# One gather in 64 of a graph kernel's layers moved from POOL to single-row DMAs on SP

### What does this kernel compute?

```python
h = jnp.maximum(_layernorm(x), 0.0)
x = x + gat(h, W, a, edges)                  # softmax over each node's edges
h = jnp.maximum(_layernorm(x), 0.0)
# graph convolution on h, row = src, col = dst
deg = segment_sum(ones, col); dinv = rsqrt(deg)
norm = (dinv[row] * dinv[col])[:, None]
for k in range(5):
    agg = segment_sum(h[row] * norm, col, num_segments=N_NODES)
    h = h @ W0[k].T + agg @ W1[k].T
x = x + h
```

### Which lines change?

In every layer, step 60 of each 64 (13 of the 832) is left out of POOL's gathers. SP fetches its 128 rows with 128 DMAs of one row each: it loads the 128 source indices to SBUF with a DMA, reads them into registers 16 at a time, and issues each row's DMA at the address in its register, into one of two step buffers that lie in memory free in this stage. It may do so once PE has read that buffer's last step, 128 steps earlier. PE waits for the step's 128 rows and takes it from that buffer. The stores of the tiles and of the output, which SP issued in the layers, are issued by ACT right after it has made the tile. PE's loop over the layer's bodies is unrolled by eight bodies, with the first four in front.

```diff
--- before.py
+++ after.py
@@ -47,6 +47,10 @@
 NEG = -1e30
 FULL, PART = (ET - 1) // P * P, (ET - 1) % P
 REST = E - (ET - 1) * P
+
+APART = 4 * BODY
+OWN = APART - GROUP
+FETCHES = STEPS // APART
 BANKS = 4
 CREDIT = BANKS
 AHEAD = 2
@@ -105,6 +109,8 @@
     dout = sb("dout", [P, NT])
     ysc = sb("ysc", [P, NT])
     ybuf = sb("ybuf", [P, U, PX])
+    fetch = wA[:, :, 0:D]
+    fetch_idx = BOTH[0:1, NT * D:(NT + 1) * D].bitcast(I32).rearrange("p (b e) -> p b e", b=2)
     tileS = onehot[:, AHEAD:BANKS, :]
     tileT = sb("tileT", [P, 2, 2, P])
     wB = tileT[:].rearrange("p u c m -> p u (c m)")
@@ -201,6 +207,8 @@
     last_ps, last_ready = S("last_ps"), S("last_ready")
     x0_now, term_ps, first_term, term_done = S("x0_now"), S("term_ps"), S("first_term"), S("term_done")
     res_sent, res_in = S("res_sent"), S("res_in")
+    fetch_in = [[S(f"fetch_in{k}_{b}") for b in range(2)] for k in range(1, LAYERS + 1)]
+    idx_in = [S("idx_in0"), S("idx_in1")]
     out_ready, out_sent = S("out_ready"), S("out_sent")
 
 
@@ -326,18 +334,41 @@
 
             send_y(0)
             sp.dma_start(res_table.rearrange("(n p) f -> p n f", p=P), res3).then_inc(res_sent, 16)
-            for k in range(1, LAYERS):
-                send_y(k)
-                if k == LAYERS - 2:
+
+            def load_indices(g, b):
+                sp.dma_start(fetch_idx[:, b, :], src[bass.ds((g * APART + OWN) * P, P)].rearrange("(p e) -> p e", p=1)).then_inc(idx_in[b], 16)
+
+            def fetch_rows(k, g, b, loads):
+
+                sp.wait_ge(step_summed, k * STEPS + (g - 2) * APART + OWN + 1 + CREDIT)
+                sp.wait_ge(idx_in[b], 16 * loads)
+                sp.nop(nofuse=True)
+                for part in range(0, P, BODY):
+                    _, nodes = nc.values_load_multi_w_load_instructions(
+                        fetch_idx[:, b, part:part + BODY], engines=(mybir.EngineType.SP,), min_val=0, max_val=N - 1,
+                        skip_runtime_bounds_check_because="an edge's source is a node")
+                    for u, n in enumerate(nodes):
+                        sp.dma_start(fetch[part + u:part + u + 1, b, :], y_table[(k - 1) % 2][bass.ds(n, 1), :]).then_inc(fetch_in[k - 1][b], 16)
+
+            per_layer = (FETCHES + 1) // 2, FETCHES // 2
+            for k in range(1, LAYERS + 1):
+                for u in range(U):
+                    sp.wait_ge(y_sent[u], 16 * NB * k)
+                if k == LAYERS - 1:
                     sp.wait_ge(res_sent, 16)
                     sp.dma_start(SUMS[(LAYERS - 1) % 2][:, 0:NT, :], res_table.rearrange("(n p) f -> p n f", p=P)).then_inc(res_in, 16)
-            done = SUMS[(LAYERS - 1) % 2]
-            with sp.Fori(0, NT - 1) as n:
-                sp.wait_ge(out_ready, n + 1)
-                sp.dma_start(out[bass.ds(n * P, P), :], done[:, bass.ds(n, 1), :]).then_inc(out_sent, 16)
-            sp.wait_ge(out_ready, NT)
-            sp.dma_start(out[(NT - 1) * P:N, :], done[0:LAST, NT - 1, :]).then_inc(out_sent, 16)
-            sp.wait_ge(out_sent, 16 * NT)
+                so_far = [(k - 1) * n for n in per_layer]
+                load_indices(0, 0)
+                load_indices(1, 1)
+                with sp.Fori(0, FETCHES // 2 - 1) as i:
+                    for b in range(2):
+                        fetch_rows(k, 2 * i + b, b, i + (so_far[b] + 1))
+                        load_indices(2 * i + b + 2, b)
+                last = FETCHES - 3
+                fetch_rows(k, last, 0, so_far[0] + per_layer[0] - 1)
+                load_indices(last + 2, 0)
+                fetch_rows(k, last + 1, 1, so_far[1] + per_layer[1])
+                fetch_rows(k, last + 2, 0, so_far[0] + per_layer[0])
 
 
         @block.gpsimd
@@ -385,6 +416,8 @@
                     pool.wait_ge(step_summed, past * GROUP + CREDIT)
                     for u in range(GROUP):
                         t = g * GROUP + u
+                        if t % APART == OWN:
+                            continue
                         pool.indirect_dma_start(rows[:, t % BODY, :], None, table,
                                                 bass.IndirectOffsetOnAxis(ap=gidx[:, t:t + 1], axis=0)).then_inc(rows_landed[g % RING_GROUPS], 16)
 
@@ -466,24 +499,38 @@
 
             def finish_tiles(k):
                 now = SUMS[(k - 1) % 2]
-                with act.Fori(0, NB) as i:
+
+                def finish(i, u):
+                    n = i * U + u
+                    added = act.value_load(lastadd[0:1, bass.ds(n, 1)], min_val=1, max_val=STEPS)
+                    act.wait_ge(step_added, added + (k * STEPS + CREDIT))
+                    if k == 1:
+                        act.wait_ge(term_done, n + 1)
+                    tile = now[:, bass.ds(n, 1), :]
+                    if k < LAYERS:
+                        act.wait_ge(y_sent[u], (NB * k + i) * 16)
+                        act.nop(nofuse=True)
+                        act.activation(ybuf[:, u, 0:D], tile, ACT.Copy, scale=dinv[:, bass.ds(n, 1)]).then_inc(y_ready, 1)
+                        act.wait_ge(y_ready, k * NT + n + 1)
+                        act.dma_start(y_table[k % 2][bass.ds(n * P, P), :], ybuf[:, u, 0:D]).then_inc(y_sent[u], 16)
+                    else:
+                        act.nop(nofuse=True)
+                        act.activation(tile, tile, ACT.Copy, scale=dout[:, bass.ds(n, 1)]).then_inc(out_ready, 1)
+                        act.wait_ge(out_ready, n + 1)
+                        if isinstance(n, int) and n == NT - 1:
+                            act.dma_start(out[n * P:N, :], now[0:LAST, n, :]).then_inc(out_sent, 16)
+                        else:
+                            act.dma_start(out[bass.ds(n * P, P), :], tile).then_inc(out_sent, 16)
+
+                with act.Fori(0, NB - 1) as i:
                     for u in range(U):
-                        n = i * U + u
-                        added = act.value_load(lastadd[0:1, bass.ds(n, 1)], min_val=1, max_val=STEPS)
-                        act.wait_ge(step_added, added + (k * STEPS + CREDIT))
-                        if k == 1:
-                            act.wait_ge(term_done, n + 1)
-                        tile = now[:, bass.ds(n, 1), :]
-                        if k < LAYERS:
-                            act.wait_ge(y_sent[u], (NB * k + i) * 16)
-                            act.nop(nofuse=True)
-                            act.activation(ybuf[:, u, 0:D], tile, ACT.Copy, scale=dinv[:, bass.ds(n, 1)]).then_inc(y_ready, 1)
-                        else:
-                            act.nop(nofuse=True)
-                            act.activation(tile, tile, ACT.Copy, scale=dout[:, bass.ds(n, 1)]).then_inc(out_ready, 1)
+                        finish(i, u)
+                for u in range(U):
+                    finish(NB - 1, u)
 
             for k in range(1, LAYERS + 1):
                 finish_tiles(k)
+            act.wait_ge(out_sent, 16 * NT)
 
 
         @block.vector
@@ -1052,17 +1099,24 @@
             first_values(PAIRS, U)
 
 
-            def layer_body(k, i, dense):
+            def layer_body(k, g, j, dense):
+
+                g, b, nth = g
+                i = g * 4 + j
                 for h in range(RING_GROUPS):
-                    pe.wait_ge(rows_landed[h], ((k - 1) * BODIES + i + 1) * (16 * GROUP))
+                    missing = 16 if h == RING_GROUPS - 1 else 0
+                    pe.wait_ge(rows_landed[h], ((k - 1) * FETCHES + g) * (APART * 4 - missing) + ((j + 1) * 16 * GROUP - (missing if j == 3 else 0)))
                     for s in range(GROUP):
 
                         T = (k * BODIES + i) * BODY + h * GROUP + s
+                        own = j * BODY + h * GROUP + s == OWN
+                        if own:
+                            pe.wait_ge(fetch_in[k - 1][b], nth * (16 * P))
                         pe.wait_ge(onehot_ready, T + 1)
                         pe.wait_ge(step_added, T + 1)
                         for w in range(2):
-                            last = nc.tensor.matmul(agg[:, s, w * D:(w + 1) * D], onehot[:, s, w * P:(w + 1) * P], rows[:, h * GROUP + s, 0:D],
-                                                    start=True, stop=True)
+                            last = nc.tensor.matmul(agg[:, s, w * D:(w + 1) * D], onehot[:, s, w * P:(w + 1) * P],
+                                                    fetch[:, b, :] if own else rows[:, h * GROUP + s, 0:D], start=True, stop=True)
                         last.then_inc(step_summed, 1)
                     if dense and h == 1:
                         m = i - LATE
@@ -1076,10 +1130,12 @@
                         last.then_inc(term_ps, 1)
 
             for k in range(1, LAYERS + 1):
-                with pe.Fori(0, LATE) as i:
-                    layer_body(k, i, False)
-                with pe.Fori(LATE, BODIES) as i:
-                    layer_body(k, i, k < LAYERS)
+                for j in range(4):
+                    layer_body(k, (0, 0, 1), j, k < LAYERS and j >= LATE)
```

(4 more changed lines are left out.)

### What did one profiled run look like?

One profiled execution on the slowest core, in us unless ns is written; L12 is line 12 of the kernel. 1 busy time (PEld: TensorE's weight loads), 2 busy tenths in 40 slices (PEclk: granted clock), 3 DMA queues, 4 the chain that ended last, 5 costly groups with the idle time before them and its releaser, 6 DMA issues.

```text
span 6863.8 us, 107565 instructions
## 1 busy us (share of the span) xinstructions
PE 5179.2 (75%) x24157; PEld 4132.9 (60%) x24157; DVE 5111.0 (74%) x11948; ACT 823.6 (12%) x3000; POOL 4818.5 (70%) x5076
## 2 busy tenths in 40 slices
PE   4776666657888887777777777777888887777777
PEld 3666556646666665666665666665666665555555
DVE  5477777787888887777776777777777777777777
ACT  1345555530000000000000000000000000000000
POOL 1576666526777777777777777777777777777776
PEclk8788888869999999999999999999999999999999
DMA  4333333314333333333333333334333333333333
GB/s 127 93 103 99 103 102 100 91 46 145 111 112 111 112 111 103 110 110 110 110 110 102 109 110 110 110 110 140 111 111 110 111 111 103 110 110 110 110 110 102
DMA packets 326620, 741.70 MB, mean 108 GB/s; under 512 B 87305, under 2 KB 166590, under 8 KB 326462
## 3 DMA queue, kind: packets, MB, share of 16 engines
q0 software_dynamic: 239616, 658.04, 33.9%
q1 hardware_dynamic: 86846, 82.19, 3.6%
HBM read 686.94 MB, written 52.95 MB: 108 GB/s over the span
## 4 chain that ended last, share of the span: by engine, by line
POOL 34%; issue 23%; PE 21%; DVE 12%; DVEq 6%; DMA 3%; ACT 0%; another core or an unknown queue 0%; POOLq 0%; SPq 0%; ACTq 0%
POOL RING L388 34%; PE psum L1064 13%; PE psum L991 4%; DMA RING<-y_table,gidx 3%; DVE onehot L700 2%; DVEq L724 2%; DVE BOTH L835 2%; DVE BOTH L735 2%; DVE RING L835 1%; PE psum L1075 1%; DVE onehot L703 1%; DVEq L219 1%; PE psum L944 1%; DVEq L835 1%; PE psum L924 1%
## 5 line engine op out<-in xcount | busy, mean ns | idle before, releaser
L388 POOL DMA_INDIRECT RING<-y_table,gidx x4160 | 3965.6, 953 | 1383.0 <-issue 1213.0
L1064 PE MATMUL psum<-RING,onehot 128*128 128x256 f32 x16640 | 3952.5, 388 | 1138.5 <-DVE onehot L700 529.8
L1064 PEld LDWEIGHTS psum<-RING,onehot 128*128 128x128 f32 x16640 | 3050.8, 190 | 2031.9 <-DVE onehot L700 1557.7
L835 DVE TENSOR_TENSOR BOTH<-BOTH,psum 128x512 f32 x2496 | 1708.4, 684 | 556.4 <-PE psum L1064 552.7
L700 DVE TENSOR_SCALAR onehot<-iota_free,loc 128x256 f32<-128x256 f32 x4162 | 1529.0, 367 | 297.2 <-PE psum L1064 181.9
L835 DVE TENSOR_TENSOR RING<-RING,psum 128x512 f32 x1664 | 1138.8, 684 | 381.8 <-PE psum L1064 380.2
L371 POOL DMA_INDIRECT RING<-att_table,gidx x832 | 801.3, 963 | 519.2 <-issue 232.7
L991 PE MATMUL psum<-onehot,RING 128*87 128x128 f32 x4992 | 761.0, 313 | 364.3 <-DVE onehot L703 282.0
L991 PEld LDWEIGHTS psum<-onehot,RING 128*87 128x87 f32 x4992 | 668.7, 181 | 435.7 <-DVE onehot L703 329.8
L428 ACT ACTIVATE RING<-RING 128x64 f32<-128x64 f32 x2496 | 598.7, 333 | 1.9
L735 DVE TENSOR_TENSOR BOTH<-BOTH,psum 87x384 f32 x832 | 456.8, 549 | 83.5 <-PE psum L991 79.6
(11 more groups left out here) (171 smaller groups left out, 1264.9 us busy)
## 6 DMA issues: line engine op xcount, KB each, us to landing
RING<-y_table,gidx POOLq DMA_INDIRECT x4160
y_table<-ybuf SPq DMA_DIRECT2D x245, 128.0 KB, 1.9
RING<-att_table,gidx POOLq DMA_INDIRECT x832, 2.8
res_table<-RING SPq DMA_DIRECT2D x1, 6272.0 KB, 24.5
BOTH<-res_table SPq DMA_DIRECT2D x1, 6272.0 KB, 27.3
out<-BOTH SPq DMA_DIRECT2D x48, 128.0 KB
BOTH<-mask_table SPq DMA_DIRECT2D x25, 192.0 KB
RING<-in_x SPq DMA_DIRECT2D x1, 4224.0 KB, 14.5
```

The source lines that it names most:

```text
L388: pool.indirect_dma_start(rows[:, t % BODY, :], None, table, bass.IndirectOffsetOnAxis(ap=gidx[:, t:t + 1], axis=0)).then_inc(rows_landed[ ...
L835: return nc.vector.tensor_tensor(t, t, agg[:, b, :].rearrange("p (w f) -> p w f", w=2), ALU.add)
L1064: last = nc.tensor.matmul(agg[:, s, w * D:(w + 1) * D], onehot[:, s, w * P:(w + 1) * P], rows[:, h * GROUP + s, 0:D], start=True, stop=True)
```

### How long did it take before?

| | before |
|---|---|
| median of three runs | 6860.43 us |
| profiled execution | 6865.82 us |
| its span | 6863.8 us |
| PE busy | 5179.2 us (75%) |
| VectorE (DVE) busy | 5111.0 us (74%) |
| ScalarE (ACT) busy | 823.6 us (12%) |
| GpSimd (POOL) busy | 4818.5 us (70%) |
| indirect DMAs, software queue | 658.04 MB, 33.9% of the 16 DMA engines |
| DMAs with direct addresses, hardware queue | 82.19 MB, 3.6% |

### Did it help?

Run time went down by 1.2%.

The changed kernel took 6775.17 us (median of four runs, 6770.59 to 6778.46) against 6859.81 us before: 84.6 us less, ratio 0.9879, 95% interval 0.9867 to 0.9892, which is 74 to 91 us. The profiled execution spans 6776.7 us, where the one before spans 6863.8 us.

A forecast was written before the change was run, and what follows sets the result against it. POOL's gathers were taken to pace the five layers at 1.245 us each; 65 fewer save 80.9 us, with SP's fetches hidden and nothing counted for ACT's stores: 6860.4 - 80.9 = 6779.5 us, range 6760 to 6860 us.

The forecast's parts named there:

- PE and DVE can follow: In the layers, PE and DVE keep up with fewer gathers, since over 64 steps they need only one step's time less.
- Count nothing for the stores on ACT: In the layers, tile stores move from SP to ACT, which has little to do; no time counted for that.
- A row costs SP 0.485 us, 62 us for 128: SP's single-row fetches: 0.332 us store issue, 0.084 us register work and 0.069 us register load; 62 us for 128 rows.
- the turning point: SP's cost per fetched row beyond which PE waits for SP: near 0.62 us a row.
- The fetches stay hidden, also for a layer's first fetch: SP finishes ahead of PE; a layer's first fetch starts together with POOL, wanted at step 60, about 75 us later.
- The strongest way to a slower kernel: SP's row DMAs at 0.72 us each make PE wait in the layers: 8940 us; slower by over 0.2% given 0.25.

### Why was the prediction right, and where it was not?

**The main cause.** The kernel became 84.6 us faster (6775.17 against 6859.81 us, ratio 0.9879) because POOL, whose indirect gathers pace the five layers, issues 65 fewer of them, at some 1.25 us each. The prediction took a rate of 1.245 us from 3965.6 us of busy time and 1213.0 us of idle time without a wait, over 4160 gathers, and said 80.9 us and 6779.5 us. The rate is slightly low: another 173 of the same 0.305 us gaps, 52.7 us, are booked as waits for PE, and with them a gather is 1.258 us and 65 of them 81.7 us. In the traces, POOL's busy and idle time in the layers fell by 80.8 us and the layers themselves by 82.2 us. That the medians differ by 84.6 us is within their interval of 74 to 91 us. With SP's fetches and POOL's omissions both undone, and the stores by ACT and the unrolled loop kept, the kernel took 6864.78 us against 6864.55 before the change. With two gathers in 64 left out instead of one (the rows of the second fetched by nobody and missing from the sums), it took 158.0 us less than before. The amount follows the number of gathers.

**"PE and DVE can follow."** Right: DVE needs 1.05 us a step (0.684 + 0.367), and it idles less ahead of its additions the more gathers POOL drops: in three of the layers 556.4, 506.2 and 464.7 us, in the other two 381.8, 346.8 and 315.7 us, with none, 65 and 130 left out.

**"Count nothing for the stores on ACT."** Right: with only these and the unrolled loop the ratio was 0.9994 (0.9983 to 1.0005). That covers the two together; each alone was not run.

**"A row costs SP 0.485 us, 62 us for 128."** The sum held, 62.4 us measured, but its terms did not. The prediction took 0.332 us for issuing, from a store of 128 rows; a single row took 0.225 us. It took 0.084 us for register work, and that was 0.037 + 0.029 us. It took 0.069 us as a row's share of a register load, and that was 1.229 / 16 = 0.077 us. These make 0.368 us; the other 0.12 us per row are gaps between SP's instructions that no row of the trace before showed. Two misses of opposite sign cancelled, and with the estimate only 0.13 us a row from the turning point, that was luck. The prediction also left out what lies between two fetches: they start 64.3 and 67.5 us apart by turns, 65.9 us in the mean and not 62, still well under POOL's 63 x 1.245 = 78.4 us. Why every second distance is longer stays open.

**"The fetches stay hidden, also for a layer's first fetch."** This step failed in two of five layers. It took it that the first fetch starts together with POOL. In layers 1 and 4 SP first issues a transfer of 6272 KB for the residual. Behind it two small loads, of the indices that the row DMAs need, took 16.89 and 18.22 us to issue instead of 0.55, and in layer 4 their data came another 7.9 us later. In layer 4 the first row DMA left 28.3 us after that transfer, against 2.6 us after the start of the index loads in layer 2. PE stood for 11.05 us, and POOL for one wait of 3.7 us where 0.3 us is usual. So the lateness cost about 3.4 us; the ring of 16 steps between POOL and PE took up the rest. In layer 1 PE stood for 6.35 us and POOL not at all. That the cause is SP's own queue is shown by runs with 144 rows a fetch: with SP issuing the residual's transfers PE waited 14.9 and 18.9 us, POOL 7.8 and 11.7 us, and the kernel gained 65.5 us; with ACT issuing them PE waited 6.4 us in layer 1 and not at all in layer 4, POOL's longest wait was 0.3 us, and the gain was 83.4 us. The lengths of the two layers fell with it, from 1046.8 to 1038.9 us and from 1051.3 to 1039.9 us, and those of the other three stayed within 1 us. In layer 1 something is left even so: the first row DMA still left 8.4 us after POOL's first gather, against 23.3 us with SP issuing the transfer and 1.9 us in layer 4, and why stays open. The Trainium skill, in "DMA: Bandwidth & Descriptors", section "Queues, rings and completion order", says that each DMA engine takes the descriptors of a ring in order. The 7.9 us for the indices behind the large transfer agree with that.

**The strongest way to a slower kernel.** It was SP becoming slower than POOL, and rested on a single-row DMA taking SP 0.72 us, as one small load in the trace before did. It took 0.225 us, so the condition did not come true. Why that early load took 0.72 us stays open; it was the last of several loads issued back to back, one of which took 5.23 us to issue, so it may have been held up by them. The mechanism exists all the same: with 176 row DMAs a fetch, SP's mean cycle was 89.5 us against POOL's 78.4, and the kernel took 7497.42 us. And fetching cost the other engines nothing that shows: with POOL gathering the fetched steps too, so that only the fetches were added, the ratio was 1.0000 (0.9987 to 1.0012).

### What carries over to other kernels?

Where one engine issues at a fixed rate and paces a stage, work moved off it is worth its number times the full period, busy and gap together, until the engine that takes it needs longer per cycle than the pace leaves; compute both cycles, and know the distance. Price an engine's issue loop by the start-to-start distance of a whole batch, since durations of the single instructions left out a quarter of it here (0.12 of 0.4875 us), and over several batches, since every second one here took 3 us more. And look at what else stands in the helper's queue at the moment its first result is due: small urgent loads belong on a queue that has no large transfer ahead of them.

### What did the runs show of the hardware?

- A single-row DMA of 1 KB at an address from a register takes SP 0.225 us to issue, less than the 0.332 us of a 128-row store. In 100 us of the layers (3500 to 3600 us) with 83 such DMAs issued, SP's queue moved 170 packets and 0.09 MB:

```profile
q10 hardware_dynamic: 576, 0.52, 1.6%
q1 hardware_dynamic: 170, 0.09, 0.4%
```

  These are queue, packets, MB and share of the 16 DMA engines. Two packets a row, while ACT's four stores of 128 rows (q10) made 576, or 144 each: the 128 rows and 16 more. The Trainium skill, in "DMA: Bandwidth & Descriptors", section "Why a DMA increments its semaphore by 16 and not by 1", says that on this path only the engines that a DMA is split over post to the semaphore. The packets agree with that if a row goes over one engine (one packet of data and one for the semaphore) and a store over 16; the trace does not name the engines.
- The issuing itself was held up by an earlier transfer of the same queue: 18.22 us for two index loads of 0.5 KB behind 6272 KB on SP, 0.53 us with that transfer on ACT's queue.
- After 11.05 us without work, PE's next four matmuls took 2.04 us where the same four took 1.13 us with no gap ahead of them. The granted clock was 0.96 of full speed from 4700 to 4765 us, ahead of the gap, and 0.73 from 4781 to 4786 us, behind it. In the kernel whose PE waited for SP in every fetch the granted clock was 0.90 from 2600 to 3600 us, where the kernel with 144 rows had 0.99.
